# Six-layer windowed attention stack: rotary tables built tile by tile, LayerNorm vector folded into the FFN bias, preceding keys on a diagonal, new engine order

## What was changed

- The tables of a layer are made one tile at a time, two slots ahead, behind the scaling of the probabilities, instead of four tiles at a layer's end.
- The LayerNorm vector `ln_b` is no longer added to each tile on VectorE. TensorE multiplies it by the up weights once a layer (six products of one column), VectorE adds the FFN bias, and the sum is the bias of the GELU and of the product.
- Preceding keys of a tile's first window leave `band`: the values of the tile before's last 32 tokens and the probabilities are moved by DMA so that four heads lie along the partitions, with zeros beside the diagonal, and two matmuls of 128 columns take the place of 16 of 32 columns in each half.
- On TensorE `project_v(m, 0)`, `score`, `project_v(m, 1)`, `down` and `turn(m, 0)` change places; on ScalarE `v_copy`, `norms`, `turned_out` and `own_bands`; on VectorE `maxima` goes ahead of `normalise(m, 1)` and `finish` ahead of `cosines(m, 1)`. The load of the FFN weights comes two steps sooner.

```diff
--- before.py
+++ after.py
...
         probT = sb("probT", [P, 2, 2, HEADS, W])
-        band = sb("band", [P, 2, P // W + 1, HEADS, W])
+        band = sb("band", [P, 2, P // W, HEADS, W])
+        v_prev = sb("v_prev", [P, 2, 2, 2, HD])
+        diag = sb("diag", [P, 2, 2, 2, PAIRS // 2, W])
         o_sb = sb("o_sb", [P, PAIRS, P])
...
         eps = sb("eps", [P, 2])
+        bias = sb("bias", [P, 2, 2 * FF])
         ps_q, ps_k = ps("ps_q", [P, INNER]), ps("ps_k", [P, INNER])
...
         a_up = ps_q[:, 0:FF * P]
+        ps_bias = ps_q[:, N:N + 2 * FF]
...
         band_moved = [sem(f"band_moved{par}") for par in range(2)]
-        MOVED = 16 * (P // W)
+        MOVED = 16 * (P // W - 1)
+        v_prev_moved = [sem(f"v_prev_moved{par}") for par in range(2)]
+        diag_moved = [sem(f"diag_moved{par}") for par in range(2)]
+        not_first = lambda n: sum(k % TILES != 0 for k in range(n % 2, n + 1, 2))
+        not_last = lambda n: sum(k % TILES != TILES - 1 for k in range(n % 2, n + 1, 2))
         def wait(eng, s, value):
...
                     par = n % 2
-                    for wd in range(P // W):
-                        rows = slice(W * wd, W * wd + W)
-                        keys = slice(W * ((wd - 1) % 4), W * ((wd - 1) % 4) + W)
-                        sp.dma_start(band[keys, par, wd if wd else P // W], probT[rows, par, 0]).then_inc(band_moved[par], 16)
+                    for wd in range(1, P // W):
+                        rows, keys = slice(W * wd, W * wd + W), slice(W * (wd - 1), W * wd)
+                        sp.dma_start(band[keys, par, wd], probT[rows, par, 0]).then_inc(band_moved[par], 16)
+                    if n % TILES:
+                        for g in range(4):
+                            heads = probT[0:W, par, 0].rearrange("k (e r g) q -> k e r g q", e=2, r=2)
+                            sp.dma_start(diag[W * g:W * g + W, par, :, :, g], heads[:, :, :, g]).then_inc(diag_moved[par], 16)
+                def move_values(n):
+                    sp.wait_ge(v_out, 2 * n + 2)
+                    wait(sp, valued, 2 * n)
+                    for g in range(4):
+                        heads = v_sb[P - W:P, n % TILES].rearrange("k (r g d) -> k r g d", r=2, g=4)
+                        sp.dma_start(v_prev[W * g:W * g + W, n % 2].rearrange("k r e d -> k r (e d)"),
+                                     heads[:, :, g]).then_inc(v_prev_moved[n % 2], 16)
                 def weights(layer, step):
...
                     if step == 0:
-                        sp.wait_ge(tables, layer - 1)
+                        sp.wait_ge(tables, TILES * (layer - 1))
                         st.load_gain(sp, layer)
...
                         st.load_o(sp, layer)
-                    if step == 6:
+                    if step == 4:
                         st.load_ff(sp, layer)
                 def period(m):
...
                         move_bands(m - 2)
+                        if (m - 2) % TILES < TILES - 1:
+                            move_values(m - 2)
                     weights(m // TILES + 1, m % TILES)
...
                     wait(pe, hid_done, FF * (n - 2))
+                    if x == 0:
+                        wait(pe, bias_done, (n + 2) // TILES)
                     for p in range(PAIRS):
...
                     for p, e, rows, h, cols in heads:
-                        mm = pe.matmul(ps_vo[rows, P * p:P * p + P], v_sb[:, c, cols], band[:, n % 2, 0:P // W, h, :],
+                        mm = pe.matmul(ps_vo[rows, P * p:P * p + P], v_sb[:, c, cols], band[:, n % 2, :, h, :],
                                        start=(p == 0), stop=(c == 0), skip_group_check=True)
                     if c:
-                        for p, e, rows, h, cols in heads:
-                            mm = pe.matmul(ps_vo[rows, P * p:P * p + W], v_sb[P - W:P, c - 1, cols],
-                                           band[P - W:P, n % 2, P // W, h, :], start=False, stop=True, skip_group_check=True)
+                        if r == 0:
+                            pe.wait_ge(v_prev_moved[(n - 1) % 2], 64 * not_last(n - 1))
+                            pe.wait_ge(diag_moved[n % 2], 64 * not_first(n))
+                        for e in range(2):
+                            rows = slice(HD * e, HD * e + HD)
+                            mm = pe.matmul(ps_vo[rows, :].rearrange("d (p q) -> d p q", q=P)[:, :, 0:W], v_prev[:, (n - 1) % 2, r, e, :],
+                                           diag[:, n % 2, e, r], start=False, stop=True, skip_group_check=True)
                     mm.then_inc(valued, 1)
                 def attn_out(n):
...
                         mm.then_inc(done, 1)
+                def project_bias(layer):
+                    pe.wait_ge(st.ff_w[layer % 2], 48 * (layer // 2 + 1))
+                    pe.wait_ge(normed, 2 * (TILES * layer + 2) + 1)
+                    for k in range(2 * FF):
+                        mm = pe.matmul(ps_bias[:, k:k + 1], st.up[:, layer % 2, k, :], st.vec[:, layer % 2, 1:2],
+                                       start=(k == 0), stop=True, skip_group_check=True)
+                    mm.then_inc(bias_proj, 1)
                 def down(n):
...
                         project_qk(m, 0)
+                        project_v(m, 0)
                     if scores:
...
                         centred(m - 3)
-                    if head:
-                        project_v(m, 0)
                     if scores:
                         score(m - 1, 0, 2)
+                        score(m - 1, 2, 3)
                     if tail:
...
                     if scores:
-                        score(m - 1, 2, 3)
+                        score(m - 1, 3, PAIRS)
                     if head:
                         project_v(m, 1)
-                    if scores:
-                        score(m - 1, 3, PAIRS)
                     if tail:
                         up(m - 3)
+                    if head and m % TILES == 2:
+                        project_bias(lay(m))
                     if live(m - 2):
                         values(m - 2, 0)
+                    if tail:
+                        down(m - 3)
                     if head:
                         turn(m, 0)
-                    if tail:
-                        down(m - 3)
                     if live(m - 2):
...
                 def v_copy(n, h):
                     act.wait_ge(v_proj, 2 * n + h + 1)
-                    wait(act, valued, 2 * (n - TILES + 2))
+                    wait(act, valued, 2 * (n - TILES + 1))
+                    if n >= TILES and n % TILES < TILES - 1:
+                        wait(act, v_prev_moved[n % 2], 64 * not_last(n - TILES))
                     act.activation(v_sb[:, n % TILES, N * h:N * h + N], ps_vo[:, :], ACT.Copy).then_inc(v_out, 1)
                 def turned_out(n, x):
                 def rstds(n):
                     act.wait_ge(var_done, n + 1)
-                    wait(act, xn_half, n)
+                    wait(act, xn_done, n)
                     act.activation(rstd[:, :], var, ACT.Ln, bias=eps[:, 1:2]).then_inc(var_ln, 1)
...
                 def gelu(n):
                     act.wait_ge(gate_done, n + 1)
+                    act.wait_ge(bias_done, lay(n) + 1)
                     wait(act, hid_done, FF * n)
                     for k in range(FF):
-                        bias = st.vec[:, lay(n) % 2, 3 + FF + k:4 + FF + k]
-                        act.activation(gel[:, k, :], gate[:, P * k:P * k + P], ACT.Gelu, bias=bias).then_inc(gelu_done, 1)
+                        gate_bias = bias[:, lay(n) % 2, FF + k:FF + k + 1]
+                        act.activation(gel[:, k, :], gate[:, P * k:P * k + P], ACT.Gelu, bias=gate_bias).then_inc(gelu_done, 1)
                 def period(m):
...
                         squares(m, 0)
+                        v_copy(m, 0)
+                        norms(m, 0)
                     if live(m - 1):
                         turned_out(m - 1, 1)
-                    if head:
-                        norms(m, 0)
                     if live(m - 2):
-                        own_bands(m - 2, (0, 1))
+                        own_bands(m - 2, (0,))
+                        own_bands(m - 2, (1,))
+                        own_bands(m - 2, (2,))
                     if head:
...
                         centred_square(m - 3)
-                    if head:
-                        v_copy(m, 0)
                     if live(m - 2):
-                        own_bands(m - 2, (2,))
+                        own_bands(m - 2, (3,))
                     if tail:
...
                         norms(m, 1)
-                        v_copy(m, 1)
-                    if live(m - 2):
-                        own_bands(m - 2, (3,))
                     if tail:
                         act.preload_act_table_set("gelu_and_others")
+                    if head:
+                        v_copy(m, 1)
+                    if tail:
                         gelu(m - 3)
...
```

(58 more changed lines are left out.)

## The program it belongs to

```python
# input x: (4, 512, 128); the stages after and before the stack are left out
def local_attention(q, k, v):              # window 32: each window sees itself and the one before
    ...
    bk2, bv2 = (look(bk), look(bv))        # preceding window's keys beside the window's own
    mask = (it < jb) | (it > jb + w) | (jb == -1)
    sim = jnp.einsum('bhwie,bhwje->bhwij', bq, bk2) * QK_SCALE
    sim = jnp.where(mask, -jnp.finfo(sim.dtype).max, sim)
    attn = jax.nn.softmax(sim, -1)
    out = jnp.einsum('bhwij,bhwje->bhwie', attn, bv2)
    return out.reshape(b, h, n, d)

def attn_layer(x, Wqkv, qs, ksc, Wo):      # 16 heads of 64
    q, k, v = jnp.split(x @ Wqkv, 3, -1)
    ...
    q = l2norm(q) * qs
    k = l2norm(k) * ksc
    q = q * cos * scale + rotate_half(q) * sin * scale
    k = k * cos * inv + rotate_half(k) * sin * inv
    return local_attention(q, k, v) @ Wo   # heads joined

def ffn_layer(x, g, bln, W1, b1, W2, b2):  # 128 -> 2 x 341 -> 128
    xn = (x - mu) / jnp.sqrt(var + 1e-05) * g + bln
    a, gate = jnp.split(xn @ W1 + b1, 2, -1)
    return a * jax.nn.gelu(gate, approximate=False) @ W2 + b2

for i in range(6):
    x = attn_layer(shift_tokens(x), ...) + x
    x = ffn_layer(shift_tokens(x), ...) + x
```

## Where the time went without the edit

| | |
|---|---|
| time, median of 3 runs | 619.66 us (618.94 to 622.82) |
| profiled execution, its own time | 619.35 us |
| its span, slowest core | 617.6 us |
| stack, first to last cosine product | 44.5 to 468.3 us |
| busy share, TensorE / VectorE / ScalarE / GpSimd | 83% / 73% / 68% / 59% |
| 273 to 344 us, four periods: VectorE / ScalarE / GpSimd busy | 60.98 / 57.78 / 51.63 us of 71 |
| value matmuls against preceding keys (L561), 16 of a half tile | 0.65 us |
| GpSimd idle ahead of the sines of q (L894), at 297.57 us | 3.81 us |
| squares of q (L643), copy of turned k (L660), norms (L690) start | 292.18, 293.11, 294.49 us |
| granted TensorE clock, 131 to 415 us | 1.00 |

### Its profile

The page is one execution under the profiler, slowest core; times in us unless marked ns, Lnnn a source line. Parts: engine busy times, 40 slices in busy tenths (PEclk is TensorE's granted clock), DMA queues, the critical chain, the costliest instruction groups (busy, mean ns, idle before and its releaser), DMA issues. The chain is left out here.

```text
span 617.6 us, 16122 instructions; the slowest of 8 cores (614.2 to 617.6 us)
## 1 busy us (share of the span) xinstructions
PE 514.4 (83%) x6588; PEld 351.4 (57%) x6588; DVE 453.0 (73%) x686; ACT 422.4 (68%) x743; POOL 364.1 (59%) x220
## 2 busy tenths in 40 slices
PE   4455779999998999899998999989998684678855
PEld 3123447567675766676675676666667573344433
DVE  3544777788889888788987888888887515378843
ACT  3243468788887888788886888878886634267753
POOL 0056886766697766777677667777666101476400
PEclk9776799999999999999999999999998966666677
DMA  3910000211013121022211211100200003000010
GB/s 96 313 64 1 2 18 20 85 53 30 7 48 97 54 58 47 16 86 55 58 53 52 65 42 48 53 19 20 58 18 14 23 2 94 4 1 1 1 40 8
DMA packets 15482, 28.11 MB, mean 46 GB/s; under 512 B 4272, under 2 KB 8368, under 8 KB 14640
## 3 DMA queue, kind: packets, MB, share of 16 engines
q1 hardware_dynamic: 15408, 27.08, 15.3%
HBM read 20.64 MB, written 0.13 MB: 34 GB/s over the span
## 5 line engine op out<-in xcount | busy, mean ns | idle before, releaser
L894 POOL TENSOR_TENSOR wa_qks<-wa_qkn,wa_tab_s 128x512 f32<-128x512 f32 x96 | 147.9, 1562 | 87.8 <-DVE wa_qkn L768 87.8
L900 POOL TENSOR_TENSOR wa_qkc<-wa_qkc,wa_qks 128x1024 f32<-128x1024 f32 x48 | 113.0, 2355 | 28.3 <-DVE wa_qkc L777 24.4
L762 DVE TENSOR_REDUCE wa_ssq<-wa_sq 128x16 f32<-128x1024 f32 x48 | 58.3, 1215 | 45.9 <-ACT wa_sq L643 45.9
L673 ACT ACTIVATE wa_band<-wa_probT 32x512 f32<-32x512 f32 x96 | 60.2, 628 | 27.7 <-DVE wa_probT L804 25.9
L777 DVE TENSOR_TENSOR wa_qkc<-wa_qkn,wa_tab_c 128x1024 f32<-128x1024 f32 x48 | 73.5, 1531 | 0.9
L500 PE MATMUL wa_ps_q<-st_qkv,XS 128*128 128x512 f32 x96 | 52.9, 677 | 8.0 <-DVE XS L838 3.2
L556 PE MATMUL wa_ps_vo<-wa_band,wa_v_sb 128*64 128x128 f32 x768 | 54.3, 285 | 0.4 <-ACT wa_band L673 0.4
L904 POOL TENSOR_TENSOR wa_prob<-wa_prob,wa_srec 128x1024 f32<-128x1024 f32 x24 | 45.7, 1906 | 13.2 <-DVE wa_srec L797 13.2
L511 PE MATMUL wa_ps_vo<-st_qkv,XS 128*128 128x512 f32 x96 | 51.6, 619 | 2.2 <-ACT wa_v_sb L648 2.2
L570 PE MATMUL wa_ps_t<-wa_o_sb,st_o 128*128 128x128 f32 x384 | 49.9, 286 | 1.4 <-ACT wa_o_sb L679 1.4
L643 ACT ACTIVATE wa_sq<-wa_ps_q 128x1024 f32<-128x1024 f32 x24 | 24.6, 1026 | 38.2 <-PE wa_ps_q L500 38.2
(11 more groups left out here) (189 smaller groups left out, 1114.0 us busy)
## 6 DMA issues: line engine op xcount, KB each, us to landing
st_qkv<-in_w_qkv SPq DMA_DIRECT2D x6, 1024.0 KB, 5.6
wa_band<-wa_probT SPq DMA_DIRECT2D x96, 64.0 KB, 2.0
st_qkv<-in_w_qkv SPq DMA_DIRECT2D x6, 512.0 KB, 4.5
st_o<-in_w_o SPq DMA_DIRECT2D x6, 512.0 KB, 4.5
st_up<-in_w_up SPq DMA_DIRECT2D x6, 384.0 KB, 3.5
st_down<-in_w_down SPq DMA_DIRECT2D x6, 192.0 KB, 3.2
st_gain<-in_qk_gain SPq DMA_DIRECT2D x6, 128.0 KB, 3.7
X<-in_x SPq DMA_DIRECT2D x4, 64.0 KB, 2.8
```

The costliest lines, as they stand in the source:

```text
L673: act.activation(band[rows, n % 2, wd], probT[rows, n % 2, 1], ACT.Copy).then_inc(band_own, 1)
L762: dve.tensor_reduce(ssq[:, x, :], sq[:, x], AX.X, ALU.add).then_inc(ssq_done, 1)
L894: last = pool.tensor_tensor(qks[:, x, :, to], qkn[:, x, :, src], table, ALU.mult)
L900: pool.tensor_tensor(qkc[:, x], qkc[:, x], qks[:, x], ALU.add).then_inc(rotated, 1)
```

## On the chip

New time over old: 0.9723, so faster.

The kernel after takes 604.04 us in the median (602.27 to 604.86), a ratio of 0.9723 to the kernel before (95% interval 0.9689 to 0.9757): about 17 us less. All times are of executions in which neither die ran slower than the other at a lower granted clock. The profiled core spans 603.1 us.

What follows compares the result with a forecast made beforehand. VectorE was taken to close the normal period's loop, with TensorE's 16.4 us as a floor. 619.7 − 9.4 (tables) − 6 (periods) + 6.6 (folded vector) = 610.9, forecast 611 us, range 599 to 622.

Steps and rivals of the forecast that it cites:

- Tables: GpSimd at layer borders: two products of 1.27 us delay scaling and transpose; built tile by tile, 5 × 1.89 = 9.4 us saved.
- VectorE's order: VectorE's normal period: the end of a tile ahead of the k cosines covers most of a 1.60 us gap.
- later exponential: ScalarE's exponential comes later, behind the down projection and the turn of q; one of the stalls returning most of the gain.
- The normal period: Pipeline period without table work in the 24-tile stack: 17.69 us becomes 17.4 us, 24 × 0.25 = 6 us saved.
- new stalls: Late k copy, late square of the centred tile and later exponential keep the period above the 16.4 us floor, at 17.4 us.
- late copy of k: ScalarE's copy out of PSUM waits behind the norms of q, ending about half a microsecond after TensorE could project k.
- way to a slower kernel: Late k copy and late square stretch each of 24 periods by 0.4 us: 626.5 us; chance of slower 0.12.
- The folded vector: Twelve more weight loads per layer on TensorE, 1.5 us, part in slack: 1.1 us × 6 = 6.6 us added.
- TensorE as the floor: TensorE's 16.8 us per period, with value matmuls cut from 1.3 to about 0.9 us, makes 16.4 us a floor.
- The transfers: The added DMA transfers are small and land before they are needed; no time was charged.

## Review

### Why the prediction was right, and which of its steps missed

**The cause.** Measured were 604.0 us instead of 619.7, inside the forecast range of 599 to 622 and 7 us under the forecast of 611. Two things make the gain of 2.8%. One is the tables: built tile by tile in the kernel before, and nothing else changed, they took the time to 613.0 us (ratio 0.9875). The other is the new order of work together with the diagonal, worth the rest of the ratio, 0.0152 or 9.4 us. Neither the new order nor the diagonal gives that by itself:

| mean period, us, tables by tile | keys in the band | keys on the diagonal |
|---|---|---|
| old order | 17.69 | 17.70 |
| new order | 17.96 | 17.42 |

(The first cell has no folded vector, the others have; in the new order with the diagonal the fold changed nothing, 17.39 against 17.42 us.) In the old order the period is closed by waits between engines, which shorter matmuls do not shorten: VectorE stands 1.60 us until the squares of q come. The kernel before shows it too: its normal periods take 17.7 us whether they hold preceding keys or not. With the diagonal and the fold in the old order TensorE's matmuls were busy 272.3 instead of 276.7 us of the 284 from 131 to 415 us, and the difference became waits for the finished x and the hidden product. The new order takes most of those waits away, and then TensorE is the limit: what its products of values take longer comes through in full. From the start of the values on own keys to what follows the preceding keys, half a tile takes 1.24 us with the diagonal and 1.61 without, and 36 halves × 0.37 = 13.3 us. With the diagonal taken out of the new order the kernel took 616.2 us, a ratio of 0.9931 against 0.9723, which is 12.9 us more. The waits of the other engines lie close behind: with the addition back on VectorE and no bias product TensorE's matmuls were busy only 275.6 of the 284 us, and the kernel was no faster.

**Tables: right, a little high.** The forecast said that GpSimd's two products of 1.27 us delay the scaling and the transpose at five layer borders, 5 × 1.89 = 9.4 us. Built by tile in the kernel before, with nothing else changed, the tables saved 7.7 us (6.4 to 9.1); over twenty periods of the trace it was 8.9 us (362.64 − 353.73), and every period of 19.6 us became one of 17.7, with nothing added to the others.

**VectorE's order: right.** The forecast said that ending a tile before the cosines of k covers most of VectorE's 1.6 us gap. After, the gap is 0.43 to 0.65 us. With VectorE's order alone put back it was up to 1.6 us again, TensorE waited up to 0.9 us for x, and the kernel took 612.1 us, a ratio of 0.988. The later exponential that the forecast named is there as well, a new gap of 0.8 us a period on VectorE.

**The normal period: mis-sized.** This is the step that missed. The forecast took 17.4 us for a period without the bias product, 24 × 0.25 = 6 us saved; the trace has 17.17 us there, and 24 × 0.52 = 12.5 us. Too much was charged for new stalls: 1.0 us above the floor of TensorE's work. The late copy of k does hold TensorE up, 0.28 to 0.47 us in a period. But with the copy put ahead of the norms of q again, the normal period got only 0.05 us shorter (ratio 0.9715 against 0.9723): TensorE then waited up to 0.6 us for the square of the centred tile instead. Two waits that lie one behind the other on the same path are one cost, and the forecast counted on each. Its way to a slower kernel, 626.5 us by these two, did not come. It also left out that VectorE's products get faster when they no longer meet GpSimd: the cosines of k took 1.82 us before, and 1.22 to 1.57 us after.

**The folded vector: cost too high, sum unseen.** Its product was priced at 1.1 us a layer. The two periods that it touches take 17.52 and 17.60 us instead of 17.17, 0.78 us a layer, 4.7 us in all, where 6.6 were forecast. The forecast put the removed 0.71 us down as a relief of VectorE; in fact the fold as a whole is worth nothing, since the kernel after with the addition back on VectorE and no bias product took 603.4 us against 604.0. In the new order the addition takes a median of 363 ns and not 705. Of the product's 1.3 us on TensorE a part is covered, as forecast, by the tile without preceding keys, which lies in the same period.

**TensorE as the floor: right in kind, too low.** The forecast took 16.8 us of TensorE's work in a period, less 0.4, as the floor under which no order can go. The 16.8 were read from 67.56 us in a stretch of 71 that holds one of the long periods; a normal period of the kernel before with preceding keys has 17.52 us of matmuls in 17.69. The diagonal saves 2 × 0.37 = 0.74 us a tile and not 0.4, since its products hold TensorE 2 × 0.34 us and not the 0.9 us that the forecast gave them. After, such a period has 17.02 us of matmuls in 17.17. So the floor was put 0.6 us too low and the stalls above it 0.85 us too high; that 17.4 came as near to 17.17 as it did is in part luck. The periods stay at 17.17 us and above because TensorE has almost no idle time left in them and took up the bias product.

**The transfers: right.** They were to land before they are needed. From 45 to 470 us TensorE waited for one of the new ones once, 0.3 us.

On which engine is the limit, the Trainium skill, in Perfetto Trace Analysis, section Identifying the Most-Contended Engine, warns that matmul busy time is a poor measure of the distance to the roofline and points to LDWEIGHTS busy time, beside the rate of arithmetic, instead. The traces agree that matmul busy time does not tell: it is 99% of a normal period in the kernel before (17.52 of 17.69 us) and in the kernel after (17.02 of 17.17), yet shorter matmuls gave nothing in the one order and came through in full in the other. LDWEIGHTS is 12.43 and 12.19 us in the same two periods, 70% and 71%, and does not part them either; the runs with one part put back do.

What stays open: what ScalarE's and TensorE's new orders are worth apart from one another. With VectorE's order alone put back the kernel lost about 10 us, with all three about 6, so the parts of the order do not simply add up. Not run either is the diagonal in the old order without the fold; that it would gain nothing there is argued from the periods without the bias product, which took 17.7 us like the others.

### What to carry to other kernels

In a pipeline of several engines, look first for work that stalls all of them once in a while, such as a table built in one piece, and cut it up into idle time of the same engine: that part can be forecast by subtraction, and here came out within 2 us. Shortening an engine's work pays only where the order of work makes that engine the limit, so a reordering and a shortening have to be tried together: the shorter matmuls left the period of the old order at 17.7 us, the new order without them lost 3.5 us, both gave 9.4 us. A high busy share does not say which engine limits; put one part back and see whether its time comes through. When several new waits lie behind one another on one path, charge for the longest and not for their sum.

### What the runs showed of the hardware

Some of VectorE's instructions, the products of two tiles above all, get longer when they run beside GpSimd's, and whichever starts first wins. Timeline of the kernel after:

```profile
251.52 1.23 DVE L821 TENSOR_TENSOR wa_qkc<-wa_qkn,wa_tab_c 128x1024 f32<-128x1024 f32 x1
...
251.56 3.53 POOL L946 TENSOR_TENSOR wa_qks<-wa_qkn,wa_tab_s 128x512 f32<-128x512 f32 x2 [2.42 <-DVE wa_qkn L812]
...
257.84 2.51 POOL L946 TENSOR_TENSOR wa_qks<-wa_qkn,wa_tab_s 128x512 f32<-128x512 f32 x2
```

The cosines of q start 0.04 us ahead of the sines and take their 1.23 us; the pair of sines takes 3.53 us, where the pair of k, with no such product at its start, takes 2.51. The other way round, cosines of k that start while GpSimd multiplies took 1.8 us in the kernel before and 2.24 us with VectorE's order put back, where GpSimd's pair kept its 2.49 us. Timeline of the kernel before:

```profile
305.34 1.81 DVE L777 TENSOR_TENSOR wa_qkc<-wa_qkn,wa_tab_c 128x1024 f32<-128x1024 f32 x1
```

The sum of squares, which reads one tile, keeps its 1.22 us at 252.68 us, in the middle of the sines. This fits the rule of the Trainium skill, SBUF — State Buffer, section Who interferes with whom: "A DVE instruction with two SBUF inputs contends with a GpSimd instruction that reads SBUF". The same section of the Trainium skill says that issue order decides who waits. By that section of the Trainium skill `tensor_scalar` can contend too, in its modes that use both ports, and the traces agree: 705 ns beside the sines, 363 ns where it met only their end. In the kernel before it ended 0.09 us after them (301.20 and 301.11 us).

A product of one column costs TensorE its weight loads: the six products of the bias are 12 loads that took 1.42 us together, and their 12 matmuls 1.40 us. That is twice the 0.75 us that six loads with 128 columns behind them took, so here the number of columns hardly mattered.

Eleven transfers of a tile instead of four, most of them in small packets, did no harm: the core moved 30,456 packets instead of 15,482 (15,408 of them under 512 bytes, instead of 4,272), TensorE's only wait for one of the new transfers in the stack was 0.3 us, and they landed in 1.9 us in the median.
